# Fused columns ordered by kind, values turned in pairs, first normalisation scaled on ScalarE

**Profiler page.** How to read it: one execution, slowest core, us unless ns; L and a number is a source line. 1 busy time by engine, 2 the same in 40 slices (tenths; PEclk the granted TensorE clock), 3 DMA queues, 4 the chain that set the end, 5 groups by cost and what they waited for, 6 DMA issues and landing times.

```text
span 564.3 us, 19367 instructions
## 1 busy us (share of the span) xinstructions
PE 482.4 (85%) x8358; PEld 365.8 (65%) x8358; DVE 466.1 (83%) x818; ACT 332.3 (59%) x605; POOL 249.8 (44%) x249
## 2 busy tenths in 40 slices
PE   3456889999999999999999999999999796844897
PEld 2234576767776777776767677777777574633675
DVE  7757689898989898989898989898989896724797
ACT  0024375858585858585858585858585958542121
POOL 0014465646465555555555555555555554300000
PEclk9668899999999999999999999999999999856799
DMA  8210101010101010110011010111000000000154
GB/s 255 79 57 5 55 12 49 16 45 11 50 21 40 13 47 21 40 28 33 20 42 26 35 26 34 29 34 29 3 12 3 3 2 2 2 2 1 59 198 190
DMA packets 11829, 23.00 MB, mean 41 GB/s; under 512 B 2144, under 2 KB 5856, under 8 KB 11744
## 3 DMA queue, kind: packets, MB, share of 16 engines
q1 hardware_dynamic: 11744, 21.77, 11.9%
HBM read 13.37 MB, written 6.29 MB: 35 GB/s over the span
## 4 chain that ended last, share of the span: by engine, by line
PE 64%; ACT 16%; issue 11%; DVE 7%; POOL 1%; DMA 0%; SPq 0%; POOLq 0%; ACTq 0%; DVEq 0%
PE psA L421 15%; PE psPC L369 9%; PE psO L384 8%; PE psA L396 7%; PE psPC L462 7%; ACT vT L584 5%; PE psS L357 4%; ACT PT L567 3%; ACT OT L595 2%; PE psS L1135 2%; ACT Pr L573 2%; PE psPC L450 2%; ACT kp L553 2%; PE psPC L1135 2%; PE psA L407 2%
## 5 line engine op out<-in xcount | busy, mean ns | idle before, releaser
L657 POOL TENSOR_TENSOR Pr<-Sm,mx 128x768 f32<-128x768 f32 x64 | 94.4, 1476 | 193.8 <-DVE mx L776 193.8
L421 PE MATMUL psA<-wq,hT 128*128 128x384 f16 x576 | 111.1, 332 | 2.7 <-DVE hT L790 2.7
L567 ACT ACTIVATE PT<-psPC 128x384 f32<-128x384 f32 x128 | 62.9, 492 | 61.2 <-PE psPC L369 60.5
L369 PE MATMUL psPC<-ident,Pr 128*128 128x128 f32 x512 | 82.6, 285 | 8.7 <-ACT Pr L573 5.0
L421 PEld LDWEIGHTS psA<-wq,hT 128*128 128x128 f16 x576 | 54.5, 99 | 37.5 <-DVE hT L790 3.3
L573 ACT ACTIVATE Pr<-Pr 128x768 f32<-128x768 f32 x64 | 53.9, 842 | 33.1 <-POOL Pr L657 33.0
L369 PEld LDWEIGHTS psPC<-ident,Pr 128*128 128x128 f32 x512 | 56.5, 142 | 23.6 <-ACT Pr L573 11.7
L772 DVE SCALAR_TENSOR_TENSOR Sm<-psS,small,mask 128x768 f32<-128x768 f32 x64 | 64.8, 1012 | 7.6 <-PE psS L357 4.9
L384 PEld LDWEIGHTS psO<-PT,vT 128*49 128x49 f32 x2048 | 54.7, 127 | 20.0 <-issue 10.6
L384 PE MATMUL psO<-PT,vT 128*49 128x48 f32 x2048 | 65.0, 214 | 0.9 <-ACT PT L567 0.8
L396 PE MATMUL psA<-XNT 128*128 128x256 f32 x192 | 51.3, 422 | 14.8 <-DVE small L991 7.5
(11 more groups left out here) (105 smaller groups left out, 752.7 us busy)
## 6 DMA issues: line engine op xcount, KB each, us to landing
XNT<-x_patches SPq DMA_DIRECT2D x16, 384.0 KB, 3.9
out<-H SPq DMA_DIRECT2D x16, 384.0 KB, 2.3
H<-txt_whole SPq DMA_DIRECT2D x16, 240.0 KB
H<-emb SPq DMA_DIRECT2D x32, 40.0 KB
XNT<-tok_w SPq DMA_DIRECT2D x1, 768.0 KB, 5.4
O<-w_qkv SPq DMA_DIRECT2D x1, 768.0 KB, 7.7
H<-emb SPq DMA_DIRECT2D x16, 48.0 KB
bq_sb<-b_qkv SPq DMA_DIRECT2D x1, 384.0 KB, 7.8
```

What stands on the lines that cost most here:

```text
L369: mm = nc.tensor.transpose(psP[:, k, :], Pr[un // 2 % 2][:, 8 * (un % 2) + 2 * k:8 * (un % 2) + 2 * k + 2, :].rearrange("p a b -> p (a b)" ...
L421: mm = nc.tensor.matmul(A_bank(par, 3 + 2 * r + ch)[:, 0:384], hT16[:, hw, k, r * P:(r + 1) * P], wq16[:, ww, k, ch * 384:(ch + 1) * 384], ...
L567: nc.scalar.activation(PT[un % 2][:].rearrange("p k (v s) -> p k v s", v=2), psP.rearrange("p k (v s) -> p k v s", v=2)[:, :, :, 0:S], ACT ...
L657: nc.gpsimd.tensor_tensor(dst, src, top, ALU.subtract).then_inc(s_sub, 1)
```

**Timings so far.**

- median of 3 runs: 566.33 us (565.64 to 566.56)
- the profiled execution: its own time 566.17 us, span 564.3 us
- mean granted TensorE clock: 0.946
- busy over the span: TensorE 85%, VectorE 83%, ScalarE 59%, GpSimd 44%
- chain that ended last: TensorE 64%, ScalarE 16%, issue 11%, VectorE 7%
- first projection on the chain: begins at 35.85 us
- scaled normalised rows of block 0: 32.02 us, behind the scaled biases (0.87 us) and ones (about 1.1 us)
- last product: from 524.34 us to the end

**Computes.**

```python
h = einsum('bnf,of->bno', patches(x), W) + b + pos_emb        # 16 rows of 256 per item
h = concatenate([h, txt], axis=1)                             # 48 rows of 256, 128 items
# attention on layernorm(h)
x = inputs @ W_qkv + b_qkv                                    # 768 columns
x = x.reshape(B, 16, 48, 48)                                  # heads, rows, q|k|v of 16 each
q, k, v = split(x, 3, axis=-1)
attn = softmax(q @ k.T * scale + causal_mask)
h = h + (attn @ v).reshape(B, 48, 256) @ W_out + b_out
# feed-forward on layernorm(h) * gamma + beta
w_q = clip(round(weight / (mean(|weight|) + EPS)), -1, 1)
g = max(|xn|)                                                 # over all items
xq = clip(xn * 128 / g, -128 + EPS, 128 - EPS)
h = h + (xq @ w_q) * (g * mean(|weight|) / 128)
```

**Patch.** The host orders the columns of the fused weight and bias as all of q, all of k, all of v, with v ordered by element and then by group. The projection is made in 512 columns (q and k) and 256 (v), and v goes to its own tensor `vE`, two elements side by side in 64 columns each; a transpose turns two elements at a time, eight per block, in two groups. The scaled rows of the first normalisation move from VectorE (subtract, multiply) to ScalarE (scale and offset), with the offset made by VectorE. Lists of all engines are reordered; the first loads come in halves, some of them issued by ScalarE; the scaling of biases moves behind the first normalisation; and `pe_keep` puts transposes of the identity, whose results nobody reads, into idle places of TensorE.

```diff
+COLUMNS = (slice(0, 2 * E), slice(2 * E, 3 * E))
-        qkv = sb("qkv", [P, R, QKV])
+        qk = sb("qk", [P, R, 2 * E])
+        vE = sb("vE", [P, D, SP2])
...
+        def pe_keep(n):
+            for _ in range(n):
+                nc.tensor.transpose(psP[:, 0, :], ident[:], ident[:])
...
         def pe_turn_values(pe, s, par, part):
             if part == 0:
                 pe.wait_ge(q_ev, after(s, 6, 6))
-            rows = qkv[:].rearrange("p r (j c) -> p (r j) c", c=S)
-            for q in range(2 * part, 2 * part + 2):
-                A_free(pe, s, 9 + q)
-                for i in range(4):
-                    mm = nc.tensor.transpose(A_bank(par, 9 + q)[0:S, i * P:(i + 1) * P], rows[:, :, 2 * D + 4 * q + i],
-                                             ident[:])
-                mm.then_inc(v_mm, 1)
+            A_free(pe, s, 9 + part)
+            for i in range(4):
+                e = 8 * part + 2 * i
+                mm = nc.tensor.transpose(A_bank(par, 9 + part)[:, i * P:(i + 1) * P],
+                                         vE[:, e:e + 2, :].rearrange("p e s -> p (e s)"), ident[:])
+            mm.then_inc(v_mm, 1)
...
         def act_high(act, s, r):
-            act.wait_ge(q_ev, after(s, 6, 2 * r + 2))
+            act.wait_ge(q_ev, after(s, 6, 2 * r + 1))
...
+        def act_scale1(act, s):
+            act.wait_ge(b1, after(s, 1, 1))
+            if not (s == 0):
+                act.wait_ge(h_mm, after(s - 1, 2, 2))
+            for r in range(R):
+                nc.scalar.activation(z1[:, r, :].unsqueeze(1), H[:, s:s + 1, r * E:(r + 1) * E], ACT.Identity,
+                                     bias=nb1[:, r:r + 1], scale=rs1[:, r:r + 1]).then_inc(zz1, 1)
...
         def dve_norm1(dve, s):
             dve.wait_ge(r1, after(s, 1, 1))
             if not (s == 0):
-                dve.wait_ge(h_mm, after(s - 1, 2, 2))
-            for r in range(R):
-                nc.vector.tensor_scalar(z1[:, r, :].unsqueeze(1), H[:, s:s + 1, r * E:(r + 1) * E], mv1[:, r, 0:1],
-                                        rs1[:, r:r + 1], ALU.subtract, ALU.mult).then_inc(zz1, 1)
+                dve.wait_ge(zz1, after(s - 1, 3, 3))
+            nc.vector.scalar_tensor_tensor(nb1, mv1[:, :, 0], -1.0, rs1, ALU.mult, ALU.mult).then_inc(b1, 1)
...
         def pe_iteration(pe, s, par, prev, cur, nxt, emb):
...
+            if s == ST:
+                pe_keep(40)
...
         def pe_end(pe):
+            pe_keep(40)
...
         def act_iteration(act, s, par, prev, cur, nxt, emb):
+            if nxt:
+                act_scale1(act, s + 1)
             if s >= 2:
                 act_norm2(act, s - 2, 0)
...
+                nc.vector.memset(vE[:], 0.0).then_inc(s_one, 1)
...
             def _(pe):
-                pe.wait_ge(w_tok, 16)
+                pe.wait_ge(s_const, 1)
+                pe_keep(16)
                 pe_embed(pe, 0, 0, 0)
                 pe_embed(pe, 0, 0, 1)
+                pe_keep(24)
...
+                pe_keep(16)
                 pe.wait_ge(g_max, 1)
                 pe_rows(pe, "gamma")
+                pe_keep(5)
                 pe_columns(pe, "gamma")
+                pe_keep(10)
```

More of the change, by code:

```diff
@@ L115, in build @@
         rs2 = small[:, 39:42]
-        nb2 = small[:, 17:20]
+        nb1, nb2 = sb("nb1", [P, R])[:], small[:, 17:20]
         z2 = sb("z2", [P, R, E])
@@ L171, in build @@
         st_o = [sem(f"st_o{i}") for i in range(2)]
-        ONES = 20
+        ONES = 21
+        W_MAX = 1
         def after(s, per, k):
@@ L222, in pe_columns @@
             pe.wait_ge(row_all, ORDER.index(which) + 1)
-            nc.tensor.transpose(whole[:, 0:n], spread[0:n, :], ident[0:n, 0:n]).then_inc(col_mm, 1)
+            nc.tensor.transpose(whole[:, 0:n], rows_of[which][0:n, :], ident[0:n, 0:n]).then_inc(col_mm, 1)
         def dve_across(dve, which, op):
@@ L234, in dve_across @@
             if op == ALU.max:
-                a = nc.vector.tensor_scalar(spread[0:n, :], turned[0:n, :], small[0:n, 20:21], None, ALU.max)
+                a = nc.vector.tensor_scalar(rows_of[which][0:n, :], turned[0:n, :], small[0:n, 20:21], None, ALU.max)
             else:
-                a = nc.vector.tensor_scalar(spread[0:n, :], turned[0:n, :], 0.0, small[0:n, 20:21], ALU.mult, ALU.add)
+                a = nc.vector.tensor_scalar(rows_of[which][0:n, :], turned[0:n, :], 0.0, small[0:n, 20:21], ALU.mult, ALU.add)
             a.then_inc(row_all, 1)
@@ L259, in pe_iteration @@
                 pe_turn(pe, s - 1, 1 - par, 7)
+            if s == 0:
+                pe.wait_ge(s_abs, 1)
+                pe_rows(pe, "mean")
             if nxt:
@@ L286, in pe_iteration @@
             if prev:
+                pe_turn_outputs(pe, s - 1, 0)
+            if cur:
+                pe_values(pe, s, par, 0)
+                pe_scores(pe, s, par, 2, prev)
+            if prev:
                 pe_turn_outputs(pe, s - 1, 1)
             if cur:
-                pe_scores(pe, s, par, 2, prev)
+                pe_values(pe, s, par, 1)
             if nxt:
@@ L293, in pe_iteration @@
                 pe_project_out(pe, s - 1, 0)
+            if cur:
+                pe_turn(pe, s, par, 2)
             if nxt:
@@ L296, in pe_iteration @@
             if cur:
-                pe_turn(pe, s, par, 2)
-                pe_values(pe, s, par, 1)
+                pe_scores(pe, s, par, 3, prev)
+            if nxt:
+                pe_project(pe, s + 1, 1 - par, 2, 1)
+            if s == 0:
+                pe_columns(pe, "mean")
+            if cur:
                 pe_turn(pe, s, par, 3)
@@ L322, in pe_head @@
         def pe_head(pe):
+            pe.wait_ge(wq_max, 1)
+            pe_rows(pe, "weights")
+            pe_columns(pe, "weights")
+            pe_keep(8)
             pe_embed(pe, 1, 1, 0)
             pe_embed(pe, 1, 1, 1)
-            pe.wait_ge(wq_max, 2)
-            pe_rows(pe, "weights")
-            pe_columns(pe, "weights")
+            pe_keep(8)
             pe_norm(pe, 0, 0, 0, True)
@@ L389, in pe_embed @@
         def pe_embed(pe, s, par, part):
-            if part == 0:
+            if s == 0:
+                pe.wait_ge((w_tok, w_tok2)[part], 16)
+                pe.wait_ge((x_half, ld_x[0])[part], 16)
+            elif part == 0:
                 pe.wait_ge(ld_x[par], (s - par) * 8 + 16)
-                if not (s == 0):
-                    A_free(pe, s - 1, 0)
+                A_free(pe, s - 1, 0)
             for k in range(part * KX // 2, (part + 1) * KX // 2):
@@ L418, in pe_project @@
             A_free(pe, s, 3 + 2 * r + ch)
+            cols = COLUMNS[ch]
             for i, (hw, ww) in enumerate(((0, 0), (1, 0), (0, 1))):
                 for k in range(KT):
-                    mm = nc.tensor.matmul(A_bank(par, 3 + 2 * r + ch)[:, 0:384], hT16[:, hw, k, r * P:(r + 1) * P],
-                                          wq16[:, ww, k, ch * 384:(ch + 1) * 384], start=(i == 0 and k == 0),
-                                          stop=(i == 2 and k == KT - 1))
+                    mm = nc.tensor.matmul(A_bank(par, 3 + 2 * r + ch)[:, 0:cols.stop - cols.start],
+                                          hT16[:, hw, k, r * P:(r + 1) * P], wq16[:, ww, k, cols],
+                                          start=(i == 0 and k == 0), stop=(i == 2 and k == KT - 1))
             mm.then_inc(q_mm, 1)
@@ L508, in act_iteration @@
             if cur:
-                act_turned(act, s, par, 3)
                 act_exp(act, s, 2)
-                act_half(act, s, par, 3)
-                act_turned(act, s, par, 4)
             if nxt:
                 act_high(act, s + 1, 2)
+            if cur:
+                act_turned(act, s, par, 3)
+            if nxt:
                 act_values(act, s + 1, 1 - par, 0)
             if cur:
+                act_turned(act, s, par, 4)
+                act_half(act, s, par, 3)
                 act_turned(act, s, par, 5)
@@ L578, in act_values @@
                 act.wait_ge(o_mm, after(s - 2, 8, 8))
-            for q in range(2 * part, 2 * part + 2):
-                act.wait_ge(v_mm, after(s, 4, q + 1))
-                src = A_bank(par, 9 + q)[0:S, :].rearrange("p (e v u w) -> p u v w e", e=4, v=2, u=2)
+            act.wait_ge(v_mm, after(s, 2, part + 1))
+            for x in range(2):
+                src = A_bank(par, 9 + part)[64 * x:64 * x + S, :].rearrange("p (e v u w) -> p u v w e", e=4, v=2, u=2)
                 for hu in range(2):
-                    dst = vT[par][64 * hu:64 * hu + S, :, 32 * hu + 4 * q:32 * hu + 4 * q + 4].rearrange("p (v w) e -> p v w e", v=2)
-                    a = nc.scalar.activation(dst, src[:, hu], ACT.Copy)
-                a.then_inc(v_ev, 1)
+                    e = 32 * hu + 8 * part + x
+                    dst = vT[par][64 * hu:64 * hu + S, :, e:e + 7:2]
+                    a = nc.scalar.activation(dst.rearrange("p (v w) e -> p v w e", v=2), src[:, hu], ACT.Copy)
+            a.then_inc(v_ev, 1)
```

(95 more changed lines are left out.)

97 lines of the change are left out of this document (39 added, 58 removed).

**Forecast.** TensorE was taken to set the steady pace, busy 112.62 of 120 us, with VectorE close behind. The sum was 566.3 - 26 (steady part) - 3 (head) - 4 (tail) = 533 us, range 520 to 549 in 8 of 10 cases.

**Effect.** The edit saved 3.0% of the run time.

The changed kernel takes 549.12 us (median of 4 runs, 547.41 to 549.70) against 566.16 us before: a ratio of 0.9695, 95% interval 0.967 to 0.972. That is 17.0 us less, where 33 us less had been predicted.

What follows compares the result with a forecast made beforehand.

Steps and rivals of the forecast that it cites:

- the steady part: The repeating blocks between head and tail: each was to fall from 28.16 to 26.4 us, 26 us over 15 blocks.
- under a block of 26.4 us: Engine loads per block: VectorE about 24.1 us and ScalarE about 22, both below the forecast block length.
- its way to end slower: ScalarE's normalised rows before turned probabilities expose 1.8 us in 15 blocks, fillers overrun 8 us: about 575 us; slower 0.04.
- The work saved: TensorE's value transposes: sixteen a block cost 2.6 us; eight remain, freeing 1.3 us.
- The wait removed: TensorE's idle time before value transposes, waiting for ScalarE to empty the bank: 1.2 us a block, should mostly go.
- Some of it will reappear elsewhere: Part of the 1.2 us bank wait was to return elsewhere, as VectorE gets only a little lighter; no separate size given.
- 1.0 us a block lighter: VectorE loses three normalisation operations, 1.2 us a block, or 1.0 us net of one small new operation.
- Head and tail: Before and after the steady blocks: 3 us from moved scaling and busy TensorE, 4 us net from clock and transposes.
- the 2.7 us forecast: Tail: the last product's first group, 5.46 us at clock 0.56, takes about half at full clock, 2.7 us less.
- The feared overrun of 40 fillers: Tail: 40 filler transposes may overrun their wait; the slower case put the fillers' overrun at 8 us.

**Why the prediction was right in direction and twice too large.**

**Main cause.** The change gives TensorE less work in each of the 16 blocks, but gives most of that back by loading ScalarE in front of it: the chain of waits runs over 10 us of each 27.4 us block on ScalarE alone, and in that stretch TensorE stands idle for ScalarE 1.8 us. With the two added loads of ScalarE undone (the first normalisation's rows made by VectorE again, and the turned values paired so that ScalarE writes neighbouring elements) the kernel took 536.7 us and not 549.1, and a block 26.5 us and not 27.4: the steady part then gains 19 of the 26 us expected.

**The failed step.** The prediction counted loads: ScalarE at about 22 us a block was "under a block of 26.4 us", so its added 1.8 us were taken as free, and 26 us were expected from the steady part. It gave 5.9 us, 0.4 us a block. A load below the block says nothing of the order within it. In the changed lists, ScalarE's value copies, emptied outputs and both normalisations' rows follow each other in one stretch, and TensorE stands at its end. The prediction had named a case near this as its way to end slower, but gave it no part in the likeliest case.

**The block itself.** The prediction took a block to be 28.16 us long, from one distance in the steady part; over all 15 the mean was 27.79 us, so the two are not to be mixed. Measured as the prediction did, from one turning of values to the next, the block went to 27.70 us in the changed kernel and to 26.73 us with both loads of ScalarE undone: 0.46 and 1.43 of the 1.76 us forecast. The 26.4 us is not the sum of its terms either: 1.3 us of work and 1.2 us of waiting off 28.16 give 25.7, and the 0.7 us between stood for whatever would "reappear", without a reason for its size.

**The work saved.** Halving the value transposes was expected to free 1.3 us a block; TensorE's busy time fell by 0.9 us (26.1 to 25.2). Four of the new transposes take 0.45 us on the chain where four old ones took 0.64, yet the products with the probabilities rose from 4.0 to 4.4 us a block (40.5 us for 1,290 and 43.6 us for 1,280 of them, 128 to a block); why they did stays open. With the new transposes made twice the kernel took 554.5 us, 5.4 us more: that is what this term is worth in the changed kernel, where part of TensorE's work falls into its waits for ScalarE, and not the 20 us of 1.3 us in each of 15 blocks.

**The wait removed.** The 1.2 us a block in front of the value transposes went entirely, as forecast. But total idle time rose from 1.7 to 2.2 us, because waits for emptied outputs (about 0.75 us a block) and for normalised rows (0.6 us) took its place, and those for turned probabilities grew from 0.25 to 0.55 us. "Some of it will reappear elsewhere" was the right sentence with the wrong amount: more than all of it did.

**ScalarE's copies.** The prediction left their cost as it was. They went from 408 to 466 ns when the write took every second element, 0.5 us a block. Writing neighbours brought them to 417 ns, and that alone made the kernel 6.3 us faster (542.9 us).

**VectorE.** It was to get 1.0 us a block lighter. It got no lighter: the new three-element offset took 1,222 ns where about 0.2 us was assumed. This did not set the time. With the rows back on VectorE it was busier still (379.8 of 405 us, 364.0 in the changed kernel), and the kernel took 541.3 us, 7.9 us less. On the kernel before, the move of the rows to ScalarE alone made VectorE lighter and cost 2.8 us.

**Head and tail.** 3 and 4 us were expected, 4.6 and 6.6 came. Without the filler transposes the kernel took 554.3 us: TensorE's granted clock fell to 0.61 between 500 and 515 us where the fillers keep it at 1.00, and the tail was 5.1 us longer. The first group of the last product took 2.8 us at the full clock where it had taken 5.46, the 2.7 us forecast. The feared overrun of 40 fillers did not come: one set of 40 ended just as the rows that it waited for were ready, and after the other TensorE still waited 0.64 us. The remaining gain of head and tail, about 5 us, belongs to the reordered start, the earlier loads and the rest; it was not taken apart. Luck had a part in the outcome: the time lies at the upper edge of the stated range, 549 us, and it is 4.2 us of head and tail beyond the 7 forecast that keep it there.

**What stays open.** How much of the harm lies in the new order of the lists was not tried by itself. The wait for emptied outputs remains in every variant of the new order, 0.75 to 0.8 us a block; with the dearer products it is the likely rest of the missing gain, but neither was taken away. The new VectorE offset was not moved on its own to a place where GpSimd is idle.

**What to carry to other kernels.**

An engine whose busy share is far below the leader's can still hold the leader: before giving it work, follow the chain of waits through one period and see whether its operations there stand in one run that ends where the leader waits. Moving work off the second-busiest engine can cost time if it lands in that run: here it cost 7.9 us in the changed kernel and 2.8 us in the old one. When a layout is changed for one engine's sake, check the step with which the next engine writes it, since 50 ns on each of eight copies a block were worth 6 us here.

**What the runs showed of the hardware.**

**A tiny VectorE operation lasted until the GpSimd operation beside it was done.** The offset reads two tensors of three elements a partition. In the changed kernel it starts while GpSimd adds the bias and ends with it, by the timeline (start us, us):

```profile
294.32 1.82 POOL L697 TENSOR_TENSOR H<-H,bo_sb 128x768 f32<-128x768 f32 x1
294.93 1.24 DVE L834 SCALAR_TENSOR_TENSOR nb<-mv,small 128x3 f32<-128x3 f32 x1
```

They end at 296.14 and 296.17 us. The same operation took 155 ns where it met no GpSimd work. The Trainium skill, "SBUF — State Buffer", section "Who interferes with whom", says that a VectorE instruction with two SBUF inputs contends with a GpSimd instruction that reads SBUF, and that the order of issue decides which of the two blocks. The trace agrees: 1,222 against 155 ns, and the one that started later is the one that was held up.

**The rows with one tensor as input lasted longer too.** Back on VectorE in the changed order, the first normalisation's rows took 721 ns on average, against 386 before. They now run beside the bias addition of GpSimd:

```profile
291.11 1.81 POOL L685 TENSOR_TENSOR H<-H,bo_sb 128x768 f32<-128x768 f32 x1
```

```profile
291.71 2.01 DVE L823 TENSOR_SCALAR z<-H,mv,small 128x256 f32<-128x256 f32 x3
```

GpSimd's addition ends at 292.92 us and the three rows at 293.72, so the first of them took about 1.2 us (the longest of all 48 took 1,379 ns) and the others about 0.4. In the kernel before they ran where GpSimd was idle: in three blocks its last operation had ended 0.4 us before they began. That its addition holds them up is read from this overlap; no run moved it away.

**The step of ScalarE's write.** The copy of 48x256 values into `vT` took 466 ns with every second element written and 417 ns with groups of four neighbours, with the same shapes and the same source. The kernel before wrote groups of four as well, in 408 ns.
